# Key masking of two groups by VectorE in four instructions each, no filler matmuls, first similarities at other positions

### Which function is being tuned?

```python
h = patches(x, length=16, stride=8) @ W.T + b            # 64 x 92 x 128
# attention, 8 heads of 16
Q, K, V = heads(ln(h) @ Wq + bq), heads(ln(h) @ Wk + bk), heads(ln(h) @ Wv + bv)
h = h + softmax(Q @ K.T / sqrt(16)) @ V @ Wo + bo
# product keys: 8 heads, 2 x 64 keys, the 16 best
sim = einsum('pbnhd,hkpd->pbnhk', ln(h) @ W_q, keys)
sx, ix = top_k(sim[0], 16);  sy, iy = top_k(sim[1], 16)
scores, pk_idx = top_k(all sums sx[i] + sy[j], 16)
g = softmax(scores) * gelu(ln(h) . down_embed[pk_idx])
h = h + sum(g * up_embed[pk_idx])
```

### Which lines change?

The masked keys of groups 0 and 1 are written by VectorE alone, one `scalar_tensor_tensor` for each unit (one sequence, four heads, 128 x 368 elements) in place of one `tensor_scalar` for each head (128 x 184); the scores of each unit wait for their own instruction. ScalarE's masks, the second key matmul (to bank S2) that fed them, and `bk_head` are gone. The zero matmuls of the first ten units are gone (`FILLED` 10 to 0). For group 0 the transposes of `xn2` go from position 14 to 13, and its tile's similarities from 15 and 16 to 14 and 15. VectorE's normalisation of groups 1 and 2 goes from ahead of the unit's search blocks to behind the second of them. `FOLD_AT` and `FOLDED_AT` give the same positions as `FOLD` did.

```diff
--- before.py
+++ after.py
@@ -38,14 +38,15 @@
 XS, XSETS = 2, 6
 XRING, HRING, GSLOTS = 4, 4, 24
 DVE_FRONT, DVE_COPY, DVE_NORM, DVE_TAIL, DVE_PT = 2, 3, 3, 1, 5
-EARLY_FRONTS, FOLD, FILLED = 2, 0, 10
+EARLY_FRONTS, FILLED = 2, 0
+FOLD_AT = {0: (0,), 1: (1,), 2: (2,), 3: (3,)}
+FOLDED_AT = {2: 0, 4: 1}
 
 
 TOK, CENTER, XNT, K, Q, V = range(6)
 FRONT = (0, 1, 4, 5, 5, 6)
 CTXT, H2, CENTER2, XN2T, SIM = range(5)
-TAIL_AT = {0: (10, 11, 12, 14, (15, 16)), 1: (10, 11, 12, 14, (15, 16)), 2: (10, 11, 12, 14, (15, 17, 19, 21)),
-           3: (11, 12, 13, 15, (17, 19, 21, 23))}
+TAIL_AT = {0: (10, 11, 12, 13, (14, 15)), 1: (10, 11, 12, 14, (15, 16)), 2: (10, 11, 12, 14, (15, 17, 19, 21)), 3: (11, 12, 13, 15, (17, 19, 21, 23))}
 STEADY_TAIL = (13, 14, 15, 18, (19, 21, 23, 25))
 
 
@@ -245,7 +246,6 @@
         bq_scaled = sb("bq_scaled", [128, 1])
         warm = sb("warm", [128, 512])
         bo_all = sb("bo_all", [128, 1])
-        bk_head = sb("bk_head", [128, HEADS])
 
         xT = [sb(f"xT{i}", [128, NB, 2, NSEG]) for i in range(XRING)]
         hT = [sb(f"hT{i}", [128, NB * NP]) for i in range(HRING)]
@@ -334,9 +334,7 @@
         filled = sem("filled")
         ones_filled = sem("ones_filled")
         bq_ready = sem("bq_ready")
-        bk_ready = sem("bk_ready")
         k_masked = sem("k_masked")
-        k_ps_act, k_masked_act = sem("k_ps_act"), sem("k_masked_act")
         k_copied = sem("k_copied")
         k_placed = [[sem(f"k_placed{i}{half}") for half in range(2)] for i in range(2)]
         u_zeroed, up_zeroed = sem("u_zeroed"), sem("up_zeroed")
@@ -449,7 +447,7 @@
             def front_tok(g):
                 pe.wait_ge(x_loaded[g % XRING], 16 * (g // XRING + 1))
                 if g == 2:
-                    pe.wait_ge(k_masked, 4)
+                    pe.wait_ge(k_masked, UNITS * EARLY_FRONTS)
                 if g > 2:
                     pe.wait_ge(v_ready, g)
                 for c in range(NCH):
@@ -496,13 +494,10 @@
                 b, half, j = n // 2, n % 2, UNITS * g + n
                 if n == 0:
                     pe.wait_ge(q_ready, g + 1)
-                if n < 2:
-                    if g < DVE_FRONT:
-                        pe.wait_ge(k_masked, 2 * g + half + 1)
-                        if g == 0:
-                            pe.wait_ge(k_masked_act, half + 1)
-                    else:
-                        pe.wait_ge(k_placed[g % 2][half], 64 * ((g - DVE_FRONT) // 2 + 1))
+                if g < DVE_FRONT:
+                    pe.wait_ge(k_masked, UNITS * g + n + 1)
+                elif n < 2:
+                    pe.wait_ge(k_placed[g % 2][half], 64 * ((g - DVE_FRONT) // 2 + 1))
                 wait(pe, exp_ready, j - 2)
                 mm(S[j % 3][0:NP, 0:4 * NP], qT[g % 2][:, b * NP:(b + 1) * NP], kT[g % 2][:, b, 4 * half:4 * half + 4, :],
                    start=True, stop=True).then_inc(s_ps, 1)
@@ -658,7 +653,6 @@
             front_center(1)
             pe.wait_ge(xnT_ready, 1)
             mm(CT[:, 0:GCOLS], w_att[:, 1, :], xnT[:], start=True, stop=True).then_inc(k_ps, 1)
-            mm(S2[:, 0:GCOLS], w_att[:, 1, :], xnT[:], start=True, stop=True).then_inc(k_ps_act, 1)
             mm(PT[:, 0:GCOLS], w_att[:, 0, :], xnT[:], start=True, stop=True).then_inc(q_ps, 1)
             for b in range(NB):
                 last = mm(W1[0:NP, b * DM:(b + 1) * DM], xnT[:, b * NP:(b + 1) * NP],
@@ -699,8 +693,8 @@
                             late_uT(k)
                         if what == "out":
                             late_out(k)
-                if FOLD <= j < FOLD + 4:
-                    fold_keys(j - FOLD)
+                for part in FOLD_AT.get(j, ()):
+                    fold_keys(part)
             pe.wait_ge(gel_ready, len(DOWNS))
             pe.wait_ge(out_ready, len(LATE) - 2)
             late_uT(len(LATE) - 2)
@@ -739,16 +733,6 @@
                     act.wait_ge(bq_ready, 1)
                 run(qT[g % 2][:, 0:w], QB(g)[:, QAT(g)], ACT.Identity, bias=bq_scaled[:], scale=SCALE).then_inc(q_ready, 1)
 
-            def early_masks():
-                act.wait_ge(k_ps_act, 1)
-                act.wait_ge(bk_ready, 1)
-                src = S2[:, 0:GCOLS].rearrange("p (b k) -> p b k", k=NP)
-                for h in (2, 3, 6, 7):
-                    last = run(kT[0][:, 0:NB, h, :], src, ACT.Identity, bias=bk_head[:, h:h + 1],
-                               scale=cols[:, COL_HEAD + h:COL_HEAD + h + 1])
-                    if h % 2:
-                        last.then_inc(k_masked_act, 1)
-
             def front_k(g):
                 act.wait_ge(q_ps, g + 1)
                 for i in range(2):
@@ -854,7 +838,6 @@
             run(bo_all[:], S1[:, 0:1], ACT.Identity, bias=bias(COL_BO)).then_inc(bo_ready, 1)
             front_hc(1)
             front_q(0)
-            early_masks()
             act.wait_ge(ones_filled, 1)
             front_v(0)
 
@@ -1008,12 +991,13 @@
 
             def early_k(g):
                 dve.wait_ge(k_ps, g + 1)
-                src = KB(g)[:, 0:GCOLS].rearrange("p (b k) -> p b k", k=NP)
-                for h in (0, 1, 4, 5) if g == 0 else range(HEADS):
-                    last = dve.tensor_scalar(kT[g % 2][:, 0:NB, h, :], src, cols[:, COL_BK:COL_BK + 1],
-                                             cols[:, COL_HEAD + h:COL_HEAD + h + 1], ALU.add, ALU.mult)
-                    if h % 4 == (1 if g == 0 else 3):
-                        last.then_inc(k_masked, 1)
+                for n in range(UNITS):
+                    b, at, shape = n // 2, COL_HEAD + 4 * (n % 2), [128, 4, NP]
+                    dve.scalar_tensor_tensor(kT[g % 2][:, b, 4 * (n % 2):4 * (n % 2) + 4, :],
+                                             KB(g)[:, b * NP:(b + 1) * NP].unsqueeze(1).to_broadcast(shape),
+                                             cols[:, COL_BK:COL_BK + 1],
+                                             cols[:, at:at + 4].unsqueeze(2).to_broadcast(shape),
+                                             ALU.add, ALU.mult).then_inc(k_masked, 1)
 
             def copy_wsim(i):
                 dve.wait_ge(wsim_ps, i + 1)
@@ -1063,8 +1047,6 @@
             dve.wait_ge(mid_loaded, 48)
             early_hT(0)
             dve.tensor_scalar(bq_scaled[:], cols[:, COL_BQ:COL_BQ + 1], SCALE, None, ALU.mult).then_inc(bq_ready, 1)
-            dve.tensor_scalar(bk_head[:], cols[:, COL_HEAD:COL_HEAD + HEADS], cols[:, COL_BK:COL_BK + 1], None,
-                              ALU.mult).then_inc(bk_ready, 1)
             early_hT(1)
             early_xnT(0)
             early_k(0)
@@ -1078,8 +1060,8 @@
                 for pos in (2 * j, 2 * j + 1):
                     if pos % 2 and j + 2 < LAST_UNIT:
                         row_max(j + 2)
-                        if j in (FOLD + 2, FOLD + 4):
-                            copy_wsim((j - FOLD) // 2 - 1)
+                        if j in FOLDED_AT:
+                            copy_wsim(FOLDED_AT[j])
                     for part, run_part in ((CTXT, early_ctxT), (H2, early_h2), (XN2T, early_xn2T)):
                         g = tail_at(pos - 1, part)
                         if g is not None and g < DVE_TAIL:
@@ -1088,20 +1070,20 @@
                         f = front_at(pos - 1, part)
                         if f and f < (DVE_FRONT if part == K else DVE_COPY):
                             run_part(f)
-                    if pos % 8 == 1 and 0 <= pos // 8 - 1 < DVE_NORM:
-                        early_normalise(pos // 8 - 1)
+                    if pos == 9:
+                        early_normalise(0)
                 g = j // UNITS - 1
                 if j in INVERT_DEN_AT:
                     invert_den(INVERT_DEN_AT[j])
                 for i, (what, t, part) in enumerate(BLOCKS[blocks_until(j - 1):blocks_until(j)]):
-                    if i == 2 and j % UNITS == 0 and DVE_NORM <= g < GROUPS:
-                        invert_sums(g)
+                    if i == 2 and j % UNITS == 0 and 0 < g < GROUPS:
+                        (invert_sums if g >= DVE_NORM else early_normalise)(g)
                     if what == "first":
                         first_topk(t, part)
                     else:
                         second_topk(t, part)
-                if blocks_until(j) - blocks_until(j - 1) <= 2 and j % UNITS == 0 and DVE_NORM <= g < GROUPS:
-                    invert_sums(g)
+                if blocks_until(j) - blocks_until(j - 1) <= 2 and j % UNITS == 0 and 0 < g < GROUPS:
+                    (invert_sums if g >= DVE_NORM else early_normalise)(g)
             for i in range(4):
                 second_topk(NT - 1, i)
             single_den(LATE_OF[NT - 2])
```

### What did one profiled run look like?

One profiled execution on the slowest core, in us unless ns is written; L12 is line 12 of the kernel. 1 busy time (PEld: TensorE's weight loads), 2 busy tenths in 40 slices (PEclk: granted clock), 3 DMA queues, 4 the chain that ended last, 5 costly groups with the idle time before them and its releaser, 6 DMA issues.

```text
span 662.0 us, 16995 instructions
## 1 busy us (share of the span) xinstructions
PE 535.0 (81%) x3400; PEld 402.3 (61%) x3400; DVE 613.7 (93%) x5378; ACT 416.2 (63%) x1411; POOL 419.0 (63%) x997
## 2 busy tenths in 40 slices
PE   8998998989889987987787998888789889766123
PEld 5786776667677655765565766565666667543012
DVE  3537799899999999999999999999999999999995
ACT  4266776877677767766685677766666877544011
POOL 2013444669667758577766666876768487576585
PEclk9999897899989999989998999998888989585655
DMA  6000010000101010100010101010000000000000
GB/s 148 1 20 22 19 24 14 16 22 18 31 16 31 19 32 18 31 19 20 5 29 18 31 20 30 19 32 18 20 16 16 20 8 20 0 13 0 13 14 16
DMA packets 23396, 14.54 MB, mean 22 GB/s; under 512 B 12682, under 2 KB 22972, under 8 KB 23228
## 3 DMA queue, kind: packets, MB, share of 16 engines
q1 hardware_dynamic: 23148, 13.19, 7.9%
q10 hardware_dynamic: 144, 0.26, 0.2%
HBM read 7.59 MB, written 3.01 MB: 16 GB/s over the span
## 4 chain that ended last, share of the span: by engine, by line
DVE 78%; PE 8%; issue 7%; POOL 4%; ACT 2%; POOLq 0%; DVEq 0%; ACTq 0%
DVE sims L916 20%; DVE best L914 13%; DVE best L919 13%; DVE left L941 9%; DVE left L936 9%; DVE top L939 5%; DVE top L934 4%; DVE negm L948 4%; PE ps L600 1%; PE ps L507 1%; POOL cand L1156 1%; PE ps L456 1%; PE ps L531 1%; ACT probs L770 1%; POOL rstd L1125 1%
## 5 line engine op out<-in xcount | busy, mean ns | idle before, releaser
L770 ACT ACTIVATE probs<-ps,negm 92x92 f32<-92x92 f32 x512 | 128.5, 335 | 57.9 <-DVE negm L948 57.4
L916 DVE MATCH_REPLACE8 sims<-best,sims 128x64 f32<-128x64 f32 x736 | 144.9, 236 | 0.0
L1156 POOL TENSOR_TENSOR cand<-less 128x32 f32<-128x32 f32 (+5 forms) x506 | 123.9, 283 | 9.5 <-POOL less L1143 8.0
L595 PE MATMUL ps<-w_sim,xn2T 128*128 128x512 f32 x184 | 108.3, 674 | 1.9 <-ACT xn2T L809 1.1
L507 PE MATMUL ps<-kT,qT 128*92 128x368 f32 x256 | 104.6, 491 | 0.3 <-issue 0.2
L914 DVE MAX8 best<-sims 128x8 f32<-128x64 f32 x736 | 99.8, 236 | 0.3 <-ACT sims L823 0.2
L919 DVE MAX8 best<-sims 128x8 f32<-128x64 f32 x736 | 99.7, 237 | 0.0
L531 PE MATMUL ps<-vx,probsT 92*92 92x17 f32 x1024 | 99.6, 230 | 0.0
L531 PEld LDWEIGHTS ps<-vx,probsT 92*92 92x92 f32 x1024 | 97.3, 167 | 0.0
L1123 POOL TENSOR_SCALAR var<-ss 128x1 f32<-128x1 f32 (+2 forms) x64 | 12.1, 189 | 120.3 <-ACT junk L725 75.2
L948 DVE TENSOR_REDUCE negm<-ps 92x4 f32<-92x368 f32 x128 | 70.7, 554 | 16.7 <-PE ps L507 16.7
(11 more groups left out here) (124 smaller groups left out, 1164.0 us busy)
## 6 DMA issues: line engine op xcount, KB each, us to landing
xT<-x_dram SPq DMA_DIRECT2D x32, 186.0 KB, 2.6
kT<-k_all SPq DMA_DIRECT2D x240, 11.5 KB, 1.8
out_dram<-out_sb SPq DMA_DIRECT2D x14, 192.0 KB, 2.2
sims<-qkpack_dram SPq DMA_DIRECT2D x1, 768.0 KB
w_tok<-wpack_dram ACTq DMA_DIRECT2D x1, 256.0 KB, 3.4
w_att<-wpack_dram SPq DMA_DIRECT2D x1, 256.0 KB, 5.5
out_dram<-out_sb SPq DMA_DIRECT2D x1, 128.0 KB, 1.8
out_dram<-out_sb SPq DMA_DIRECT2D x2, 64.0 KB, 1.6
```

Source lines behind the costliest of these rows:

```text
L595: mm(FB[:], xn2T[:, xslot(t), :], w_sim[:, k * HALF:(k + 1) * HALF], start=True, stop=True).then_inc(sim_ps, 1)
L770: last = run(probs[j % 2][:, i, :], S[j % 3][0:NP, i * NP:(i + 1) * NP], ACT.Exp, bias=negm[:, j % 8, i:i + 1])
L916: last = dve.match_replace(out=src, in_to_replace=best[:, at, p, h, 0:8], in_values=src, imm_value=TAKEN)
L1156: last = tt(dst, sx, sy, ALU.add)
```

### How fast was the old version?

| | before |
|---|---|
| median of 3 runs | 663.95 us (663.23 to 665.49) |
| the profiled execution's own time | 663.83 us |
| its span | 662.0 us |
| VectorE (DVE) busy | 613.7 us (93%) |
| TensorE (PE) matmuls busy | 535.0 us (81%) |
| ScalarE (ACT) busy | 416.2 us (63%) |
| GpSimd (POOL) busy | 419.0 us (63%) |
| TensorE's granted clock, mean of the span | 0.904 |

### What happened to the run time?

New time over old: 0.9957, so close to no change.

| | before | after |
|---|---|---|
| median | 663.59 us (6 runs, 662.52 to 665.49) | 661.11 us (6 runs, 659.89 to 662.50) |
| ratio | | 0.9957, 95% interval 0.9939 to 0.9976 |
| profiled execution's own time, span | 663.83 us, 662.0 us | 662.43 us, 660.6 us |

The median fell by 2.5 us (0.37%; the ratio of the runs above makes it 0.43%), where 4.1 us were forecast, and lies inside the range. The profiled execution of the changed kernel is one of the slower three of its six runs.

A forecast was written before the change was run, and what follows sets the result against it. VectorE, all but full from 80 to 600 us, was the bound, so only an earlier start of that stretch could pay. Terms 3.5 + 0.7 + 0.3 + 0.4 - 0.8 = 4.1 us gave 659.8 us, range 656.8 to 663.0.

The forecast's parts named there:

- The chain runs through TensorE until 60 us: Until 60 us VectorE waits for TensorE; from 80 to 600 us VectorE is all but full, so gains are kept.
- Removing the zero matmuls: First ten units, on TensorE's chain: 4.0 us for all ten pairs, less some 0.5 where the next step waits: 3.5 us.
- The masks give 1.0 us: Group 1's masks on VectorE save 0.7 us; dropping the second key matmul frees 0.3 us ahead of the first scores.
- The late normalisation and the sooner similarities: Filling VectorE's 2.29 us idle before normalising group 1 gains 0.4 us; holding up TensorE's tail at group 2 costs 0.8.
- The clock: TensorE gaps before 60 us lower its clock; two or three stretches cost 2 us each, 664 to 666 us; slower 0.07.

The follow-up runs named there:

- run 2: Not a label: "that run" is the changed kernel with five zero matmuls in TensorE's wait for group 2's normalisation, 659.80 us; "2 us" is the lead lost later.

### Why the time fell by 2.5 us, and why the prediction of 4.1 us was high

The main cause: two parts of the change each gain on the chain that leads up to VectorE's full stretch, and the third part gives more than half of that back. With the masks alone the kernel took 660.79 us; with masks and no zero matmuls 658.30 us; with the rest of the change, which is the normalisation of groups 1 and 2 behind two blocks of search and the sooner similarities, 661.11 us, from 663.59. So the whole change is worth no more than its masks alone. With the normalisation alone put back ahead of the search the changed kernel took 657.02 us: the late normalisation cost 4.1 us.

Two ledgers give the sum. By the medians: masks +2.8, zero matmuls +2.5, sooner similarities +1.3 (the intervals of the two kernels overlap), late normalisation -4.1; together the 2.5 us measured. By the traces, one execution of each kernel, the unit is the lead: how much sooner than in the kernel before VectorE reaches a group's normalisation, both times counted from its first instruction `hT`. Masks +1.8, zero matmuls +3.5, late normalisation -1.6, a longer spell of half clock -1.4, sooner similarities -0.1; together 2.2 us, with 2.3 measured at the end of that trace.

- **The chain runs through TensorE until 60 us; behind that VectorE's full stretch moves as one, and all of the gain is kept.** Right for what lies behind the fourth group's normalisation: the lead was 2.17 us there (78 us) and 2.3 us at the end. Not right from 60 to 80 us. The chain comes back to TensorE at 65 and at 75 us, VectorE waits again, and only from 81 us on does its search set the pace. In that stretch 1.36 us of the lead were lost (3.53 us at group 2, 2.17 us at group 3) to a slower TensorE.
- **Removing the zero matmuls gives 3.5 us.** Right: the lead at group 2 is 5.28 us without them and 1.77 us with them, all else of the two kernels alike. With the zeros put back into the changed kernel it took 664.10 us. That the decimal agrees is luck: ten pairs at the 0.43 us of the row make 4.3 us and not the 4.0 that were counted, the 0.5 us taken off came from no row, and 3.5 us for ten is 0.35 us each. The gain seems to hang on the masks, too: with the old masks and no zeros the kernel took 663.75 us in the median and 667.75 to 671.96 us in four runs of twelve. In the one of these with a trace TensorE waited 1.22 us at 20 us and ran at half clock for most of the next 29 us; that the one caused the other is likely and not shown.
- **The masks give 1.0 us (0.7 for group 1, 0.3 ahead of the first scores).** Too low: they gave 1.8 us. Group 1's masks fell from 3.02 to 2.03 us, as the new instruction took 0.51 us and not the 0.57 estimated: 1.0 us. The first scores came 0.4 us sooner. And the two first scores together took 1.24 us instead of 1.62: 0.4 us that the sum did not have. By the program the second no longer waits for ScalarE's masks, which ran until 14.69 us while the scores began at 14.04 us; the profile names no wait there.
- **The late normalisation and the sooner similarities give 0.4 us and cost 0.8.** This is the term that was mis-sized the most. The 2.29 us of VectorE's idle time were filled, and GpSimd's sums did hold the search as forecast: the wait for them grew from 3.4 to 4.8 us, so nothing of it was left. The cost was forecast at group 2 alone, but it falls at group 1 too: TensorE's tail of group 1 starts behind the normalisation, and with two blocks of search (2.11 us) put ahead of that it came 1.0 us later (the lead at group 1 is 3.85 us with the late order and 4.82 without it); at group 2 another 0.7 us was lost (3.53 against 5.16). Together 1.6 us instead of 0.4 net. The medians say 4.1 us; for the 2.5 us between the two there is no trace.
- **The clock.** It was named as the way to no gain, before 60 us and through the missing zeros, and stood in no term of the sum. It did not fall before 60 us: TensorE was at 1.00 up to the tail of group 2. It fell behind a wait that was there all along. TensorE waited 1.57 us for group 2's normalisation before, 2.47 us after, and the half clock (1.2 GHz) lasted 3.4 us before, 6.8 us after; the lead went from 3.53 to 2.17 us. With five zero matmuls in just that wait the clock stayed full and the lead rose from 3.49 to 5.17 us, so what the clock costs there is shown, with one execution of each kernel. That the change made the spell longer is not shown. With the normalisation put back the wait was 1.48 us and the spell 6.8 us in one kernel, 1.42 us and 3.4 us in another; with the normalisation late and the old masks the wait was 2.46 us and the spell 3.4 us. So the -1.4 us may belong to the one execution. By the Trainium skill ("TensorE: Matmul & The Clock Gate", "What's actually happening") the kernels measured there showed two levels of the gate, and the moment of a change depends on where the first matmul lands in a free-running period. The rows agree with the first (1.00 and 0.50 wherever a stretch is not mixed), and with the second as far as waits of nearly one length gave two lengths of spell.

That the time came out inside the range owes something to luck: the masks gave 0.8 us more than was counted, and that hid part of what the late normalisation took.

What stays open: with the normalisation put back four of five executions took 656.17 to 657.03 us and the one with a trace 661.08 us. The ledger explains the traced one (a lead of 2.8 us at its end); for the four, fewer or shorter spells of half clock are a guess without a trace.

### What carries over to other kernels?

Idle time of an engine is worth filling only if the work put into it is waited for by nobody, and the work pushed back by it neither: here 2.1 us of search filled VectorE's wait, lengthened its next wait, and pushed back a small step that TensorE stood waiting for. Put what another engine waits for first, and price each part of a change by itself, since two parts that gain can hide a third that loses. Filler matmuls belong where the engine would stand idle and cost their full time where it would not: ten in a busy stretch cost 3.5 us, and five in one wait kept the clock full and won 1.7 us of lead between two normalisations, where the kernel without them lost 1.4 us. Later in that run 2 us were lost again, and the medians differ by 1.3 us only (659.80 and 661.11 us), with intervals that overlap.

### What did the runs show of the hardware?

- A `scalar_tensor_tensor` with both tensor operands spread by a repeated dimension (a 92-column block of PSUM read four times, a column for each head) took 2.03 us for four of 128 x 368 elements, 0.51 us each. Two `tensor_scalar` of 128 x 184 over the same elements took 2 x 0.38 us (3.02 us for eight). The row maximum over 368 elements, which repeats no read, took 0.54 us, so the repeated reads cost nothing that shows.
- Behind waits of 1.42 to 2.47 us ahead of group 2's tail, TensorE's clock stood at half for 3.4 us in four kernels and for 6.8 us in three, one execution each; two waits of one length (2.46 and 2.47 us) had one of each. On the chain, 3.4 us more or less at half clock changed the lead by 1.3 to 1.7 us there, and by 1.0 us in the spell from 95 to 115 us. With old masks and no zeros one wait of 1.22 us was followed by half clock for most of 21 to 50 us, though TensorE was then busy for 28.4 of 29 us.
